# The first block's chain of a graph-attention and mixture-of-experts kernel, rebuilt

### What does this kernel compute?

```python
def layernorm(x): ...                           # over the last axis, no gain or bias
# first layer: graph attention, one 128x128 adjacency per graph of 128 nodes
Wh = layernorm(x) @ W
s1, s2 = Wh @ a[:128, 0], Wh @ a[128:, 0]
e = leaky_relu(s1[:, :, None] + s2[:, None, :], 0.2)
attention = softmax(where(adj > 0, e, -9e15), axis=2)
x = x + gelu(layernorm(attention @ Wh) * gamma + beta)
# second layer: 8 experts, the top 2 of each row count
xn = layernorm(x) * ffn_gamma + ffn_beta
top_vals, top_idx = top_k(xn @ Wr + br, 2)      # gates: softmax of the two values
y = 0
for e in range(8):
    y = y + (gelu(xn @ W1[e] + b1[e]) @ W2[e] + b2[e]) * gate[..., e, None]
out = x + y                                     # all fp32
```

### What does the change do?

- W a: TensorE transposes W and a (two rows, loaded plain and no longer to 128 partitions), ScalarE copies, TensorE multiplies, ScalarE copies the two columns. VectorE's product and sum are gone.
- GNN gamma and beta are loaded as one row each and spread over the partitions by a product with ones.
- x W ahead of softmax: for blocks 0 and 1 `mix` is x_norm W and `project` is prob times that; before, it was prob x_norm and then times W.
- W1 comes in four transfers, with a semaphore each.
- The mask is added by an operation that also gives the row minimum of the negated score; softmax then runs on the negated score with scale -1. It was an addition, a leaky ReLU and a maximum over the row.
- `warm` is a transpose of the identity and occurs 75 times (before: a product of it, five times).
- b2's split moves from VectorE to GpSimd, and part 1 of W1's low half from GpSimd to VectorE.
- The last expert's product of the last block goes to three banks, with one signal for each graph.
- All four lists have new orders.

```diff
-        node_scores.0 scores.0 node_scores.1 warm.0 probT.0 scores.1 mix.0 project.0 probT.1 mix.1 turn_rows.0
-        warm.0 warm.0 project.1 ffn_norm.0 warm.0 warm.0 logits.0 up.0.0 up.0.1 up.0.2 scores.2 up.0.3 down.0.0
...
+        warm.0 warm.0 warm.0 warm.0 warm.0 warm.0 warm.0 warm.0 warm.0 warm.0 warm.0 warm.0 warm.0 warm.0
+        warm.0 warm.0 warm.0 warm.0 warm.0 warm.0 warm.0 W_a.0 warm.0 warm.0 warm.0 warm.0 warm.0
+        node_scores.0 warm.0 warm.0 warm.0 warm.0 warm.0 gnn_rows.0 warm.0 scores.0 mix.0 node_scores.1 warm.0
+        warm.0 warm.0 warm.0 warm.0 warm.0 warm.0 mix.1 scores.1 probT.0 warm.0 warm.0 warm.0 turn_rows.0
+        warm.0 warm.0 project.0 warm.0 warm.0 warm.0 warm.0 warm.0 warm.0 warm.0 warm.0 warm.0 warm.0 warm.0
+        warm.0 warm.0 warm.0 warm.0 warm.0 warm.0 warm.0 warm.0 warm.0 warm.0 probT.1 warm.0 warm.0 warm.0
+        ffn_norm.0 project.1 warm.0 warm.0 warm.0 warm.0 warm.0 warm.0 warm.0 logits.0 up.0.0 up.0.1 up.0.2
+        down.0.0 down.0.1 gatesT.0 bias_term.0 up.0.3 up.0.4 up.0.5 up.0.6 down.0.2 scores.2 ffn_norm.1
...
+    "ACT": """
+        W_a.0 node_scores.0 mix.0 node_scores.1 gnn_rows.0 softmax.0 split_W1_hi.0 split_W1_hi.1 split_W1_hi.2
+        probT.0 mix.1 split_W1_hi.3 affine.0 softmax.1 probT.1 ffn_norm.0 turn_rows.0 up.0.0 up.0.1 up.0.2
+        gatesT.0 affine.1 up.0.3 up.0.4 up.0.5 up.0.6 ffn_norm.1 up.0.7 softmax.2 probT.2 up.1.0 mix.2 up.1.1
...
+    "DVE": """
+        norm_stats.0 normalise.0 norm_stats.1 normalise.1 mask.0 mask.1 scores.0 probT.0 scores.1 project.0
+        affine.0 mask.2 ffn_stats.0 split_W1_lo.0 split_W1_lo.1 ffn_norm.0 norm_stats.2 norm_stats.3 probT.1
+        project.1 logits.0 normalise.2 gates.0 affine.1 bias_term.0 node_scores.2 ffn_stats.1 down.0.0
+        down.0.1 ffn_norm.1 down.0.2 scores.2 down.0.3 logits.1 down.0.4 probT.2 normalise.3 down.0.5 gates.1
...
-        node_scores.0 softmax.0 node_scores.1 split_W1_hi.0 split_W1_hi.1 split_W1_hi.2 split_W1_hi.3 probT.0 mix.0
-        softmax.1 probT.1 affine.0 turn_rows.0 mix.1 ffn_norm.0 up.0.0 up.0.1 up.0.2 affine.1 up.0.3 gatesT.0 up.0.4
...
-        norm_stats.0 normalise.0 W_a.0 norm_stats.1 mask.0 scores.0 normalise.1 mask.1 probT.0 split_W1_lo.0
-        split_b2.0 scores.1 project.0 affine.0 norm_stats.2 probT.1 mask.2 ffn_stats.0 normalise.2 ffn_norm.0
-        project.1 node_scores.2 logits.0 affine.1 gates.0 ffn_stats.1 bias_term.0 down.0.0 down.0.1 ffn_norm.1
...
-        norm_stats.0 norm_stats.1 split_W1_lo.1 split_W1_lo.2 split_W1_lo.3 project.0 split_b2.0 norm_stats.2
-        ffn_stats.0 normalise.2 ffn_norm.0 project.1 logits.0 affine.1 ffn_stats.1 ffn_norm.1 logits.1 norm_stats.3
...
+        norm_stats.0 norm_stats.1 project.0 split_W1_lo.2 ffn_stats.0 split_b2.0 ffn_norm.0 norm_stats.2
+        project.1 logits.0 split_W1_lo.3 normalise.2 affine.1 ffn_stats.1 norm_stats.3 ffn_norm.1 logits.1
...
-        score_bank = [y_bank[0] if b == 1 else bank_b for b in range(NB)]
+        turn_bank = [bank_b, y_bank[0]]
+        score_bank = [bank_a, y_bank[1]] + [bank_b] * (NB - EARLY_BLOCKS)
+        last_banks = [y_bank[(E - 1) % NYB], bank_b, bank_c]
...
-            sp.dma_start(W1_sb[:, :, :], W1.rearrange("e k h -> k e h")).then_inc(W1_loaded, 16)
-            sp.dma_start(gnn_gamma_sb[:, :], gnn_gamma.partition_broadcast(128)).then_inc(gnn_loaded, 16)
-            sp.dma_start(gnn_beta_sb[:, :], gnn_beta.partition_broadcast(128)).then_inc(gnn_loaded, 16)
+            W1v = W1.rearrange("e k h -> k e h")
+            for part in range(W1_PARTS):
+                rows_of = slice(part * (E // W1_PARTS), (part + 1) * (E // W1_PARTS))
+                sp.dma_start(W1_sb[:, rows_of, :], W1v[:, rows_of, :]).then_inc(W1_loaded[part], 16)
...
+                    pool.wait_ge(b2_loaded, 16)
+                    g.tensor_copy(b2_terms[:, :], b2_rows[:, :]).then_inc(b2_high, 1)
                     pool.wait_ge(b2_high, 1)
+                    g.tensor_tensor(b2_terms[2 * GE:3 * GE, :], b2_rows[2 * GE:3 * GE, :],
+                                    b2_terms[2 * GE:3 * GE, :].bitcast(F32), ALU.subtract).then_inc(b2_low, 1)
...
-            scalar.dma_start(a_rows[:, :, :], gnn_a.rearrange("(r k) o -> (o r) k", r=2).partition_broadcast(128)
-                             ).then_inc(w_loaded, 16)
+            scalar.dma_start(a_rows[:, :], gnn_a.rearrange("(r k) o -> (o r) k", r=2)).then_inc(w_loaded, 16)
+            scalar.dma_start(gnn_rows[:, 0, :], gnn_gamma.unsqueeze(0)).then_inc(gnn_loaded, 16)
+            scalar.dma_start(gnn_rows[:, 1, :], gnn_beta.unsqueeze(0)).then_inc(gnn_loaded, 16)
...
-                    scalar.wait_ge(W1_loaded, 16)
+                    scalar.wait_ge(W1_loaded[b], 16)
                     a.copy(W1_hi[:, part, :], W1_sb[:, part, :]).then_inc(W1_hi_ready, 1)
+                if stage == "W_a":
+                    scalar.wait_ge(W_turned, 1)
+                    a.copy(a_WT[:, :], hid_bank[0][:, 0:2 + D]).then_inc(W_turned_sb, 1)
+                    scalar.wait_ge(W_a_done, 1)
+                    a.copy(Wa_cols[:, :], hid_bank[0][:, 256:258]).then_inc(Wa_ready, 1)
+                if stage == "gnn_rows":
+                    scalar.wait_ge(gnn_spread, 1)
+                    a.copy(gnn_gain_bias[:, :, :], hid_bank[1][:, 0:2 * D].rearrange("p (r d) -> p r d", r=2)
+                           ).then_inc(gnn_spread_sb, 1)
...
-                        ins = a.activation(prob[q][:, j, :], score[q][:, j, :], ACT.Exp,
+                        ins = a.activation(prob[q][:, j, :], score[q][:, j, :], ACT.Exp, scale=-1.0 if b < EARLY_BLOCKS else 1.0,
                                            bias=neg_max[q][:, j:j + 1], accum_out=prob_sum[q][:, j:j + 1])
...
-                dve.wait_ge(down[e], b + 1)
+                last = b == NB - 1 and e == E - 1
+                if not last:
+                    dve.wait_ge(down[e], b + 1)
                 for j in range(BLOCKS[b]):
-                    ins = v.scalar_tensor_tensor(acc[q][:, j, :], y_bank[e % NYB][:, j * D:(j + 1) * D],
+                    if last:
+                        dve.wait_ge(last_rows, j + 1)
+                    y = last_banks[j] if last else y_bank[e % NYB]
+                    ins = v.scalar_tensor_tensor(acc[q][:, j, :], y[:, j * D:(j + 1) * D],
                                                  gate[q][:, j, e:e + 1], acc[q][:, j, :], ALU.mult, ALU.add)
...
-                if stage == "W_a":
-                    dve.wait_ge(w_loaded, 32)
-                    v.tensor_tensor(W_a[:, :, :], W_sb[:, :].unsqueeze(1).to_broadcast([128, 2, D]), a_rows[:, :, :],
-                                    ALU.mult).then_inc(W_a_ready, 1)
-                    dve.wait_ge(W_a_ready, 1)
-                    v.tensor_reduce(Wa_cols[:, :], W_a[:, :, :], AX_X, ALU.add).then_inc(Wa_ready, 1)
...
-                        v.tensor_tensor(mask[q][:, 0:n, :], score_bank[b][:, 0:n * N].rearrange("p (g n) -> p g n", g=n),
-                                        mask[q][:, 0:n, :], ALU.add).then_inc(a_masked, 1)
+                        for j, s12_rows in enumerate(in_bank(score_bank[b], n)):
+                            ins = v.tensor_tensor_reduce(mask[q][:, j, :], s12_rows, mask[q][:, j, :], -1.0, HUGE,
+                                                         ALU.add, ALU.min, row_min[q][:, j:j + 1])
+                        ins.then_inc(a_masked, 1)
...
-                                           ALU.mult, ALU.max).then_inc(a_lrelu, 1)
-                    dve.wait_ge(a_lrelu, b + 1)
-                    v.tensor_reduce(neg_max[q][:, 0:n], score[q][:, 0:n, :], AX_X, ALU.max,
-                                    negate=True).then_inc(a_max, 1)
+                                           ALU.mult, ALU.min if b < EARLY_BLOCKS else ALU.max).then_inc(a_lrelu, 1)
+                    if b < EARLY_BLOCKS:
+                        v.scalar_tensor_tensor(neg_max[q][:, 0:n], row_min[q][:, 0:n], LRELU_SLOPE, row_min[q][:, 0:n],
+                                               ALU.mult, ALU.min).then_inc(a_max, 1)
+                    else:
+                        dve.wait_ge(a_lrelu, b + 1)
+                        v.tensor_reduce(neg_max[q][:, 0:n], score[q][:, 0:n, :], AX_X, ALU.max,
+                                        negate=True).then_inc(a_max, 1)
...
+                last = b == NB - 1 and e == E - 1
+                if last:
+                    pe.wait_ge(r_gain, NB)
+                    pe.wait_ge(a_mix_sb, NB)
                 for j in range(BLOCKS[b]):
+                    y = last_banks[j] if last else y_bank[e % NYB]
                     cols = slice(j * N, (j + 1) * N)
                     for h in range(HH):
-                        ins = t.matmul(y_bank[e % NYB][:, j * D:(j + 1) * D], hid[e % NH][:, h, cols],
+                        ins = t.matmul(y[:, j * D:(j + 1) * D], hid[e % NH][:, h, cols],
```

(50 more changed lines are left out.)

86 lines of the change are left out of this document (40 added, 46 removed).

### What did one profiled run look like?

How to read it: one execution, slowest core, us unless ns; L and a number is a source line. 1 busy time by engine, 2 the same in 40 slices (tenths; PEclk the granted TensorE clock), 3 DMA queues, 4 the chain that set the end, 5 groups by cost and what they waited for, 6 DMA issues and landing times.

```text
span 154.4 us, 2929 instructions; the slowest of 8 cores (152.1 to 154.4 us)
## 1 busy us (share of the span) xinstructions
PE 136.2 (88%) x939; PEld 127.6 (83%) x939; DVE 108.5 (70%) x453; ACT 80.0 (52%) x158; POOL 44.6 (29%) x77
## 2 busy tenths in 40 slices
PE   0157839699999999999999999999999999999990
PEld 0046728599999999899879889998899999999990
DVE  0464989993998999996998676799384675243262
ACT  3006446237598746794473574839827332636500
POOL 5220954762222772032635303021232010000000
PEclk9999999999999999999999999999999999999999
DMA  3585991000000010000100000001000000110001
GB/s 82 134 251 141 278 279 31 0 0 4 0 4 4 2 34 0 0 4 0 51 2 4 0 0 0 0 4 54 18 0 0 4 0 0 39 33 0 0 0 51
DMA packets 9294, 5.83 MB, mean 38 GB/s; under 512 B 944, under 2 KB 8768, under 8 KB 9280
## 3 DMA queue, kind: packets, MB, share of 16 engines
q1 hardware_dynamic: 8992, 5.46, 12.6%
q10 hardware_dynamic: 288, 0.20, 0.8%
HBM read 4.60 MB, written 1.05 MB: 37 GB/s over the span
## 4 chain that ended last, share of the span: by engine, by line
PE 60%; DVE 16%; issue 8%; DMA 5%; SPq 5%; POOL 3%; ACT 1%; DVEq 0%; POOLq 0%; ACTq 0%
PE y_bank L736 31%; PE hid_bank L765 8%; PE hid_bank L766 8%; PE hid_bank L771 8%; DMA b_rows<-L_ffn_b_dram 5%; DVE acc L521 2%; PE bank_a L849 2%; DVE score L600 2%; SPq L287 1%; DVE x_norm L527 1%; PE bank_a L775 1%; DVE y_norm L527 1%; SPq L286 1%; DVE st_h L507 1%; POOL xn_lo L406 1%
## 5 line engine op out<-in xcount | busy, mean ns | idle before, releaser
L434 ACT ACTIVATE hid<-hid_bank,b_sb 128x384 f32<-128x384 f32 (+2 forms) x80 | 45.8, 604 | 32.8 <-PE hid_bank L771 32.5
L736 PE MATMUL y_bank<-W_sb,hid 128*128 128x128 f32 x512 | 62.1, 276 | 0.2 <-DVE acc L521 0.2
L736 PEld LDWEIGHTS y_bank<-W_sb,hid 128*128 128x128 f32 x512 | 60.2, 192 | 1.0 <-issue 0.5
L521 DVE SCALAR_TENSOR_TENSOR acc<-y_bank,gate,acc 128x128 f32<-128x128 f32 x128 | 36.6, 344 | 20.1 <-PE y_bank L736 19.8
L765 PE MATMUL hid_bank<-xn_hi,W_lo 128*128 128x384 f32 (+2 forms) x80 | 31.0, 388 | 0.0
L766 PE MATMUL hid_bank<-xn_hi,W_hi 128*128 128x384 f32 (+2 forms) x80 | 28.8, 360 | 0.0
L771 PE MATMUL hid_bank<-xn_lo,W_hi 128*128 128x384 f32 (+2 forms) x80 | 27.8, 358 | 0.0
L771 PEld LDWEIGHTS hid_bank<-xn_lo,W_hi 128*128 128x128 f32 x80 | 15.7, 198 | 1.5
L766 PEld LDWEIGHTS hid_bank<-xn_hi,W_hi 128*128 128x128 f32 x80 | 16.0, 200 | 1.0
L765 PEld LDWEIGHTS hid_bank<-xn_hi,W_lo 128*128 128x128 f32 x80 | 15.9, 199 | 1.0
L406 POOL TENSOR_TENSOR xn_lo<-xn,xn_hi 128x384 fp32r<-128x384 f32 (+2 forms) x5 | 5.3, 1053 | 16.9 <-ACT xn L493 16.9
(11 more groups left out here) (106 smaller groups left out, 177.0 us busy)
## 6 DMA issues: line engine op xcount, KB each, us to landing
W_sb<-L_ffn_W_dram SPq DMA_DIRECT2D x1, 1024.0 KB, 11.6
x_in<-x_dram SPq DMA_DIRECT2D x2, 256.0 KB, 7.2
adj_in<-adj_dram SPq DMA_DIRECT2D x2, 256.0 KB, 5.5
out_dram<-acc SPq DMA_DIRECT2D x2, 256.0 KB, 2.3
x_in<-x_dram SPq DMA_DIRECT2D x2, 192.0 KB, 5.9
adj_in<-adj_dram SPq DMA_DIRECT2D x2, 192.0 KB, 6.1
out_dram<-acc SPq DMA_DIRECT2D x2, 192.0 KB, 2.1
x_in<-x_dram SPq DMA_DIRECT2D x1, 128.0 KB, 3.4
```

Of the source, the lines that this page charges most:

```text
L434: a.activation(hid[e % NH][:, h, 0:tokens], hid_bank[m % NHB][:, 0:tokens], ACT.Gelu, bias=b1_sb[:, m:m + 1]).then_inc(act[m], 1)
L521: ins = v.scalar_tensor_tensor(acc[q][:, j, :], y_bank[e % NYB][:, j * D:(j + 1) * D], gate[q][:, j, e:e + 1], acc[q][:, j, :], ALU.mult, ...
L736: ins = t.matmul(y_bank[e % NYB][:, j * D:(j + 1) * D], hid[e % NH][:, h, cols], W2_sb[:, e * HH + h, :], start=(h == 0), stop=(h == HH - 1))
```

### How long did it take before?

| | |
|---|---|
| time, median of 3 runs | 157.53 us (157.21 to 157.95) |
| profiled execution: span of the slowest core (core 3) | 154.4 us |
| spans of the 8 cores | 152.1 to 154.4 us |
| TensorE busy | 136.2 us, 88% |
| VectorE busy | 108.5 us, 70% |
| ScalarE busy | 80.0 us, 52% |
| GpSimd busy | 44.6 us, 29% |
| chain that ended last | TensorE 60%, VectorE 16%, issue 8%, DMA 5% |

### What was expected?

The first block's chain was taken to bound the kernel, with TensorE almost gapless from its first expert product. Terms -8 - 1.9 - 0.5 + 3 = -7.4 gave 150.1, set at 150.5 us for less fitting orders; range 146.5 to 154.5.

### Faster or slower?

Slower: a run takes 1.1% more time than it did.

| | before | after |
|---|---|---|
| time, median | 158.32 us (20 runs) | 158.75 us (20 runs) |
| ratio, with its 95% interval | | 1.0111 (1.0085 to 1.0137) |
| spans of the 8 cores | 152.1 to 154.4 us | 154.1 to 156.7 us |
| VectorE busy, slowest core | 108.5 us | 109.1 us |

The forecast gain of 5% did not come: by the ratio the change made the kernel slower by 1.1%, or 1.8 us. The ratio compares undisturbed runs taken together, so it differs from that of the two medians, which are 0.3% apart. The kernel before scatters more (156.39 to 160.69 us) than the changed one (158.03 to 159.64 us, and one of 172.13). The mean span of the cores, over 19 executions of the changed kernel and 25 of the kernel before beside the first experiments, is 155.2 us against 154.4, 0.8 us more. So the change lost a little, 0.4 to 1.8 us by these three readings.

The account below looks back on a forecast made before the run.

Parts of the forecast that it names:

- The front of the chain: First block up to h: score rows about 1.5 us earlier, probT copied near 13.5 us, h's statistics near 14.5, 6 us earlier.
- From h to the first product: First block, h's statistics to first expert product: table load and two delays shrink, 1 to 2 us more; start at 24 us.
- The charge for VectorE: Behind the early start: VectorE, busy 19.16 of 20 us from 40 to 60, makes TensorE wait, plus 3 us.
- The work named for the charge: About 5 us on VectorE before 32 us, now behind the start: block 2's statistics and normalising, block 1's h.
- the 3 us that W a and b2's split were to give back: VectorE work saved by W_a and b2, 3 us, set against about 5 us displaced behind the start.
- The clock gain: First block's expert products: if 75 transposes keep TensorE fast, 4 us at half pace become 2, minus 1.9 us.
- The end: Last expert's rows go to three banks, so the first two of three 0.29 us additions overlap: minus 0.5 us.
- the rival named beside it: W1's parts land late, ScalarE's casts keep start near 31 us, displaced VectorE work starves TensorE 4 us: 160 us; slower 0.04.

### Why was the prediction wrong?

Forecast were 150.5 us, from a first expert product 8 us earlier, a clock gain of 1.9 us, 0.5 us at the end, and 3 us lost to a busy VectorE. Measured was a ratio of 1.0111. The main cause: the start came forward by 3.5 us in the traces instead of 8, and that was bought with VectorE and GpSimd work that had lain ahead of it and now lies behind it, on the path to the first gates and additions. On the mean of the eight cores the first expert product came 3.5 us earlier (27.53 us after 31.05) and the stretch from it to the last addition grew by 5.2 us (125.0 after 119.8), 4.45 us of it with TensorE standing. Behind the first expert product VectorE was busy 93.1 us instead of 87.5, and GpSimd 33.8 instead of 29.5, with nearly the same total for the whole kernel. (The trace of the kernel before is a short one: its cores span 153.4 us, and 154.4 on the mean of 25 others, so the start usually came forward by an estimated 4.5 us.)

**The front of the chain: right in its way, a third too large.** h's statistics were forecast near 14.5 us, 6 us earlier. They started at 15.65 us, against 20.36 in the kernel before (on the slowest core of each), and 4.0 us earlier on the mean of the cores (15.9 after 19.9).

**From h to the first product: the step that failed first.** It was put 1 to 2 us shorter, with the start at 24 us. It grew instead, from 11.1 to 11.6 us on the mean of the cores and from 11.5 to 12.9 on the slowest. One delay did go: the table load ahead of h's GELU, which held it by 1.0 us in the kernel before, now ran earlier. But the new lists put other work into the way. On core 0 it was the mask of block 2 ahead of the first sum, where it waited 1.26 us for its transfer; GpSimd's subtraction beside h_affine, 1.60 us for two pieces, where it was 1.38 in the kernel before; two subtractions of W1 on VectorE, 1.26 us, beside which GpSimd needed 1.64 us for the second norm's rstd_f instead of 0.97; and seven transposes of the identity at half clock, which held the router's product from 26.40 us, when its input was there, to 27.84. The order of this work could be read from the four new lists in the diff, its waits and its contention not. With the mask and one of the two subtractions taken out of the way the start moved from 27.53 to 26.95 us, so these two are not the 4.5 us that were missing.

**The charge for VectorE: the right mechanism, mis-sized and misplaced.** It was put at 3 us, against a gain of 8. TensorE stood 4.45 us, against a gain of 3.5. From the first product to 60 us VectorE was busy 25.9 us in the kernel before and 29.8 us in the changed one (means of eight cores), 3.9 us more in a stretch that is itself 3.5 us longer: it was busy for 89% of it before and for 92% now, so there was no room. The charge was argued from 40 to 60 us, where VectorE is busy 19.2 us before and only 17.5 to 18.6 in the changed kernel. The waits came ahead of 36 us, between the first expert products and the gates. From the first sum x + h to gate_parts, the pieces of the gates that TensorE transposes, VectorE needed 15.05 us on every core, against 10.3 to 10.7 in the kernel before. So the sum came 3.5 to 5.9 us earlier and the gates at the same time as before (34.6 to 35.8 us, after 34.1 to 36.2), and the first addition as late or later (38.4 to 39.9 us, after 37.2 to 39.5). The work named for the charge was in part other work, too: block 2's statistics stayed ahead of the start and block 3's joined them, while block 2's normalising (2.19 us) and row sums (1.21 us), its products on GpSimd and one subtraction of W1 went behind it. And the 3 us that W a and b2's split were to give back had lain ahead of the start, so they relieved nothing behind it.

**The contention with GpSimd in the new order was not charged at all.** Beside GpSimd's subtraction four normalisings took 2.19 us instead of 1.12, and beside its products two groups of small gate operations took 1.11 and 1.28 us instead of 0.16 and 0.26. With GpSimd's work moved apart from that path, and VectorE's list unchanged, the kernel took 0.9978 of the kernel before (0.9928 to 1.0028), 1.3% less than the changed kernel; in the traces the last addition came 1.0 us earlier. The Trainium skill, on its page "SBUF — State Buffer", section "Who interferes with whom", says that a VectorE instruction with two SBUF inputs, or one in a two-port mode, and a GpSimd instruction that reads SBUF exclude each other for a whole instruction. The trace agrees: the small operations waited for about the length of one of GpSimd's (1.2 to 1.3 us), and were not slowed in proportion.

**The clock gain: undone by the waits.** The 75 transposes did not keep the clock full up to the start: on every core it was at half for 3.4 to 6.8 us between 21.5 and 30.3 us, after TensorE had stood 4.4 us on each core ahead of the transpose of block 1's attention. From the first product on it was full for the most part, as forecast. But TensorE then stood 2.3 to 3.9 us for the gates, and behind the first product the granted clock was at half for 3.4 to 7.5 us, 4.6 on average, against 3.5 in the kernel before. With TensorE kept busy through that wait by 30 transposes the clock stayed full and the time fell from 1.0111 to 1.0031, 1.3 us (1.0 us by the last addition in the traces), although the gates came no earlier. Without any of the 75 transposes the kernel took 1.0161 (1.0082 to 1.0239). By the Trainium skill, page "TensorE: Matmul & The Clock Gate", section "What's actually happening", half clock is the default and activity releases it; the run with the wait filled agrees, with 0.0 us at half clock behind the first product on all eight cores.

**The end.** The split additions of the last expert were put at 0.5 us, and this term was right. The timeline of core 0 of the changed kernel (start us, us):

```profile
152.95 0.61 PE L778 MATMUL bank_c<-W_sb,hid 128*128 128x128 f32 x4
...
153.78 0.34 DVE L562 SCALAR_TENSOR_TENSOR acc<-bank_c,gate,acc 128x128 f32<-128x128 f32 x1
```

From the end of TensorE's last product (152.95 + 0.61 us) to that of the last addition (153.78 + 0.34) it takes 0.56 us. In the kernel before its three last additions ended 1.0 us behind TensorE (150.84 and 151.85 us on the slowest core). That is 0.4 us gained.

**Could another order have kept the start?** The gates put first on VectorE: 1.0079, the wait moved to the additions. The whole first block put first on VectorE: 1.0279, a wait of 5.7 us for block 2's sums. All four lists rearranged by hand: 164.57 us beside 158.11. The new stages with the old lists: 1.0062, 0.7 us of TensorE not busy, and the first product at 32.44 us. In each, VectorE's work for the next blocks came due either ahead of the first product or as a TensorE wait behind it. Leaving the subtractions of W1 out of the changed kernel brought the mean span of its cores from 155.2 to 152.4 us, 2.8 us, out of the kernel before from 154.5 to 153.2, 1.3 us. So this work costs more in its new place, but had cost something in the old one. Both runs that took work off the way to the gates and left the order of the rest alone, this one and the one with GpSimd's work moved apart, gained time on the changed kernel, so VectorE's and GpSimd's time in this stretch is shown to be on the path; that no order could hide it is not shown. No run changed TensorE's list alone. It asks for the gates 4.7 us after its first product, where the kernel before does so after 5.9, and four first products (`up`) that need no gates stand behind that entry. They could fill the wait with real work, but the next second product behind them needs the first additions, which come at 38.4 us at the earliest, so the wait may only move there; this rival was not tested.

The range went wrong with the sum: it reached from -3 to -11 us, although the one term against the gain was read from a stretch where it did not act, and the gain itself rested on one engine's start. Of the rival named beside it the first half, late transfers of W1, did not occur: three of the four parts were cast from 12.41 to 14.06 us. Its second half, TensorE starved by 4 us through the displaced VectorE work, is what happened.

### What carries over to other kernels?

Where one engine is full from its start to the end, bringing its start forward pays only if what the others did in the meantime still has a place: sum their work ahead of the new start and behind it, not only the chain, and charge for what runs side by side. Read a list of orders as part of the change: each entry ahead of the critical one is a term of the sum, with its wait and with what runs beside it. A wait that appears right behind a warmed-up start costs twice, once in itself and once in the clock; here filling it returned the second part only. And look at how far the executions of one kernel differ before subtracting two traces: here that difference, 1 us, was as large as the effect.

### What did the runs show of the hardware?

- Operations of 0.16 and 0.26 us on VectorE took 1.11 and 1.28 us beside GpSimd's multiplications, and, in the run with the old lists, a pair of normalisings 2.61 us instead of 0.82. Held back from one place, the same contention came up at the next (block 1's h_affine, 2.92 us instead of 0.87).
- Thirty identity transposes in a TensorE wait kept the granted clock at 1.00 behind the first product on all cores and were worth 1.3 us by the ratios, 1.0 us in the traces.
- An exponential behind a GELU on ScalarE loaded its table anew, 1.28 us each way; here both loads lay off the path, since the first GELU of an expert still waited for TensorE until 29.72 us.
